# Attention's half transposes wait behind the value round, and TensorE multiplies x by x in five places

### Which function is being tuned?

```python
def _L0_conv_ref(x, w_qkv, rel_h, rel_w):      # halo attention: blocks of 8x8 queries, windows of 14x14 keys, 4 heads
    qkv = jnp.einsum('bchw,oc->bohw', x, w_qkv)
    q, k, v = jnp.split(qkv, 3, axis=1)
    ...
    k = jnp.concatenate([kh + rel_h, kw + rel_w], axis=-1).reshape(-1, WIN * WIN, d)
    sim = jnp.einsum('bid,bjd->bij', q, k)
    attn = jax.nn.softmax(sim, axis=-1)
    out = jnp.einsum('bij,bjd->bid', attn, v)
    ...
x = x + _L0_conv_ref(_gn(x), ...)    # attention
x = x + _L1_conv_ref(_gn(x), ...)    # deformable 3x3 convolution
x = x + _L2_conv_ref(_gn(x), ...)    # Fourier layer: rfft2, mixing of modes, irfft2, a small correction
x = x + _L3_conv_ref(_gn(x), ...)    # 1x1 and depthwise convolutions, products of 8x8 patch spectra
```

### Which lines change?

The first value round waits only for the copies of its own window. The waits of the half transposes come behind it, on an increment of a semaphore (`halves_begun`) that nothing else waits for. A new function, `keep_warm`, multiplies 128 columns of x by 512 columns of x into a PSUM bank whose content is overwritten or never read. It is called behind the value projection (5 times), before the first three steps of attention (3, 3, 2), before the Fourier layer's first wait (10), before its mixing (10), and before the last layer's first waits (12).

```diff
+def keep_warm(nc, bank, tile, n):
+
+    for _ in range(n):
+        nc.tensor.matmul(bank[:, 0:512], tile[:, 0:P], tile[:, 0:512], start=True, stop=True)
...
                     mm.then_inc(values_done, 1)
+                keep_warm(nc, spare, x_sb, 5)
...
-                def weigh(w, g, i, c, following):
+                def weigh(w, g, i, c):
...
-                        if following is not None:
-                            may_transpose(following, 1)
-                        else:
-                            wait(pe, even_ready, w, 2, 2)
-                            wait(pe, odd_ready, w, 2, 2)
+                        wait(pe, even_ready, w, 2, 2)
+                        wait(pe, odd_ready, w, 2, 2)
...
                     if there(w + (-1)):
-                        weigh(w + (-1), g, i - 1, 0, w if there(w) else None)
-                    elif there(w):
+                        weigh(w + (-1), g, i - 1, 0)
+                    if there(w):
                         may_transpose(w, 1)
-                    if there(w):
+                        pe.sem_inc(halves_begun, 1)
                         transposed(w, 1, s)
...
                 for w in range(-2, 2 * VSRING):
+                    keep_warm(nc, ov[1], x_sb, {-2: 3, -1: 3, 0: 2}.get(w, 0))
                     step(w, w // VSRING, w % VSRING)
...
+                keep_warm(nc, yps[0], x_sb, 10)
                 pe.wait_ge(loaded_first, 64)
...
+                keep_warm(nc, hps, x_sb, 10)
                 mix(0, 0)
...
+                keep_warm(nc, vps, x_sb, 12)
                 pe.wait_ge(const_in, 80)
```

More of the change, by code:

```diff
@@ L162, in stage_attention @@
             vps = [ctx.enter_context(nc.psum_tensor(f"ap_vps{i}", [P, 512], F)) for i in range(2)]
+            spare = ctx.enter_context(nc.psum_tensor("ap_spare", [P, 512], F))
             vrow = [ctx.enter_context(nc.sbuf_tensor(f"ap_vrow{i}", [P, 4, P], F)) for i in range(VROWSETS)]
@@ L276, in stage_attention @@
             normed, pt_ready, even_ready, odd_ready = sem("normed"), sem("pt_ready"), sem("even_ready"), sem("odd_ready")
-            pv_done, keys_ready, res_step = sem("pv_done"), sem("keys_ready"), sem("res_step")
+            pv_done, keys_ready, res_step, halves_begun = sem("pv_done"), sem("keys_ready"), sem("res_step"), sem("halves_begun")
             q_loaded = [sem("q_loaded0"), sem("q_loaded1")]
@@ L522, in step @@
                     if there(w + (-1)):
-                        weigh(w + (-1), g, i - 1, 1, None)
+                        weigh(w + (-1), g, i - 1, 1)
                 for w in range(-2, 2 * VSRING):
+                    keep_warm(nc, ov[1], x_sb, {-2: 3, -1: 3, 0: 2}.get(w, 0))
                     step(w, w // VSRING, w % VSRING)
```

### What did one profiled run look like?

One profiled execution on the slowest core, in us unless ns is written; L12 is line 12 of the kernel. 1 busy time (PEld: TensorE's weight loads), 2 busy tenths in 40 slices (PEclk: granted clock), 3 DMA queues, 4 the chain that ended last, 5 costly groups with the idle time before them and its releaser, 6 DMA issues. The chain is left out here.

```text
span 1997.3 us, 65788 instructions
## 1 busy us (share of the span) xinstructions
PE 1769.2 (89%) x25685; PEld 1198.2 (60%) x25685; DVE 1178.2 (59%) x2331; ACT 1064.8 (53%) x3473; POOL 912.6 (46%) x930
## 2 busy tenths in 40 slices
PE   5799999999999999679988888869778999999999
PEld 3665555555555555345555555538746767676766
DVE  5268888888888888415655565645464334433443
ACT  2478888888888888356666566511221122211221
POOL 0178888888888888445544444300002122211222
PEclk9879999999999999889999999989788999999999
DMA  4400000000000000146565565515002311121110
GB/s 164 155 20 29 28 24 28 28 24 28 28 24 29 28 25 24 37 125 162 153 171 156 147 162 140 149 31 102 23 16 61 68 41 46 38 65 42 46 38 17
DMA packets 165112, 136.01 MB, mean 68 GB/s; under 512 B 92143, under 2 KB 148437, under 8 KB 164872
## 3 DMA queue, kind: packets, MB, share of 16 engines
q1 hardware_dynamic: 159175, 127.58, 24.3%
q0 software_dynamic: 3840, 4.94, 0.9%
q10 hardware_dynamic: 1920, 1.03, 0.2%
HBM read 74.01 MB, written 40.71 MB: 57 GB/s over the span
## 5 line engine op out<-in xcount | busy, mean ns | idle before, releaser
L349 POOL TENSOR_TENSOR at_probs<-at_probs,at_rs 128x784 f32<-128x784 f32 x288 | 429.9, 1493 | 139.2 <-DVE at_rs L372 139.2
L441 ACT ACTIVATE at_probs<-at_sc,at_nmx 128x196 f32<-128x196 f32 x1152 | 482.4, 449 | 7.1 <-DVE at_nmx L367 7.1
L367 DVE TENSOR_REDUCE at_nmx<-at_sc 128x4 f32<-128x784 f32 x288 | 280.4, 974 | 77.8 <-PE at_sc L467 77.6
L467 PE MATMUL at_sc<-at_kw,at_qw 32*128 32x196 f32 x2304 | 274.2, 358 | 9.9 <-POOL at_qw L338 7.0
L2046 POOL TENSOR_TENSOR fc_spo<-fc_prod 64x256 f32<-64x256 f32 x144 | 104.3, 724 | 384.8 <-DVE fc_prod L2105 379.4
L441 ACT ACTIVATION_READ_ACCUMULATOR at_probs<-at_sc,at_nmx 128x1 f32 x1152 | 266.2, 231 | 0.0
L503 PE MATMUL at_ov<-at_pts,at_vs 98*32 98x256 f32 x2304 | 185.6, 393 | 62.8 <-ACT at_pts L433 42.9
L381 DVE COPY at_pts<-at_pt 98x512 f32<-98x512 f32 x288 | 195.5, 679 | 65.6 <-PE at_pt L487 58.4
L433 ACT COPY at_pts<-at_pt 98x512 f32<-98x512 f32 x288 | 173.9, 604 | 99.3 <-PE at_pt L487 96.1
L2188 PE MATMUL fc_qps<-fc_wk,fc_xs 99*128 99x128 f32 x1728 | 210.4, 280 | 16.7 <-DMA fc_xs<-fc_xp 16.7
L2188 PEld LDWEIGHTS fc_qps<-fc_wk,fc_xs 99*128 99x128 f32 x1728 | 202.7, 195 | 32.0 <-issue 28.7
(11 more groups left out here) (165 smaller groups left out, 2684.3 us busy)
## 6 DMA issues: line engine op xcount, KB each, us to landing
fc_xs<-fc_xp SPq DMA_DIRECT2D x140, 120.0 KB
at_vs<-attention_values SPq DMA_DIRECT2D x288, 49.0 KB
near_corners<-dn_split SPq DMA_DIRECT2D x24, 486.0 KB
dn_stack<-near_corners SPq DMA_DIRECT2D x24, 432.0 KB
dn_patch<-near_pixels SPq DMA_DIRECT2D x24, 384.0 KB
dn_patch<-near_pixels SPq DMA_DIRECT2D x48, 192.0 KB
dn_offs<-near_maps SPq DMA_DIRECT2D x24, 243.0 KB
attention_values<-ap_vrow SPq DMA_DIRECT2D x21, 256.0 KB, 2.4
```

Of the source, the lines that this page charges most:

```text
L349: nc.gpsimd.tensor_tensor(probs[s][p][:, :, :, :], probs[s][p][:, :, :, :], rs[s][:, 2 * p:2 * p + 2, :].unsqueeze(3).broadcast_to([P, 2, ...
L367: nc.vector.tensor_reduce(nmx[s][:, 2 * p:2 * p + 2, :], sc[p][:, :, 0:2 * NK].rearrange("p b (j k) -> p b j k", j=2), AX.X, ALU.max, nega ...
L441: nc.scalar.activation(probs[s][p][:, b, j, :], sc[p][:, b, NK * j:NK * j + NK], ACT.Exp, bias=nmx[s][:, 2 * p + b, j:j + 1], accum_out=su ...
L467: mm = nc.tensor.matmul(sc[p][:, b, NK * j:NK * j + NK], qw[s][r, 2 * j:2 * j + 2, :], kw[s][r, :], start=True, stop=True)
```

### How long did it take before?

| What | Value |
|---|---|
| Median of three runs | 2057.72 us |
| The profiled execution's own time | 1999.13 us |
| Its span | 1997.3 us |
| Mean granted TensorE clock | 0.959 |
| TensorE busy | 1769.2 us (89%) |
| VectorE, ScalarE, GpSimd busy | 1178.2, 1064.8, 912.6 us |

### Did it help?

Faster: a run takes 3.9% less time than it did.

The changed kernel takes 1948.67 us, the median of ten runs (1939.56 to 1970.11), against 2049.66 us (2011.39 to 2060.04) for ten runs of the kernel before. The ratio is 0.9609, with a 95% interval of 0.9548 to 0.9669. The plain medians lie 101 us apart. The two profiled executions differ by 44.9 us only (spans of 1997.3 and 1952.4 us): the profiled execution of before, at 1999.13 us, was faster than all ten timed ones.

The account below looks back on a forecast made before the run. The prediction took TensorE to set the pace in steady attention, almost full but for one pause per window. Its terms, 49 + 13 - 2 = 60 us saved, led to 1998 us, with a range of 1966 to 2034 us.

Parts of the forecast that it names:

- the pause: In each attention window, before the value round: TensorE idles 0.39 us; 0.35 us saved in some 141 windows, 49 us.
- the slow start: At attention's start: granted clock of 0.57, 197 matmuls in 25 us against 282 later; added multiplications win back some 7.5 us.
- the late multiplications: In the mixing stretch (granted clock 0.77) and at the starts of the two last stages: may give back 6 us.
- the later stages: The mixing stretch and the starts of the two last stages, where added multiplications may give back 6 us.
- multiplications that outlast their pause: Added multiplications, meant to stand in pauses of TensorE, that run longer than these: a cost of 2 us.
- The way to the other side: Before the half transposes: separate instruction drains TensorE, weights not loaded ahead, 0.4 to 0.6 us per window; about 2065 us.

### Why was the prediction right, and where its sizes were off?

**The main cause.** Letting the first value round start without the half transposes' waits took a pause of about 0.4 us out of each of attention's windows. That counts twice. At full clock each window became 4.49 us long in place of 4.92, which over some 142 windows is 61 us. And in the three profiled executions without the pauses (the changed kernel, the moved waits with no multiplications, and the changed kernel without its three late groups) TensorE's granted clock didn't fall in attention's windows once it stood at 1.00, where the kernel before lost some 17 us to each of up to five falls. The moved waits with no multiplications took 1983.01 us against 2054.47 (ratio 0.9683), most of the gain of the whole change (0.9609).

**The direction and the mechanism were right.** The prediction said that the value round doesn't read the copies it waited for, that the moved waits would be met by the time TensorE came to them, and that ScalarE had room to follow. The pause before the value round went from 62.8 to 0.3 us, and ScalarE's idle time before its second copy from 0.59 to 0.19 us in the windows shown. The forecast of 1998 us was 0.971 of the 2057.72 us known then; the measured ratio is 0.961. As a plain time, the median of 1948.67 us lies below the range that was given (1966 to 2034), with its before at 2049.66 us. Some of the nearness is luck: the terms that were missing or too small (the falls, the pause, the slow start) and the one that was too good (the late multiplications) pulled in opposite directions.

**The pause was under-sized.** The prediction counted 0.35 us for 141 windows, 49 us. The window shortened by 0.43 us, slightly more than the 0.39 us that TensorE showed as idle, and the term was 61 us. The 62.8 us that TensorE had stood still before the value rounds, which the prediction quoted, was the better figure.

**The falls of the clock were missing.** The sum went by the one profiled execution of before, whose clock stood at 1.00 in all the later windows. That execution took 1999.13 us, while the three timed ones took 2033.87 to 2060.04, so it was not a typical one, and the table of times showed it. Profiled again, the same kernel took 2113.08 us with five falls. The ten timed executions behind the median of 2049.66 us have no clocks on record; 21 others of the same kernel, timed beside the variants, had mean clocks of 0.897 to 0.944, with 0.93 in the middle, between the 0.959 of the first profile and the 0.895 of the second. Between these two, the second had 263 us more at half clock and took 102 us more in attention, 0.39 us for each. If the ten were like the 21, a straight line between the two profiles gives about 120 us at half clock more than the first one, and 120 x 0.39 = 47 us. This is an estimate, and it closes most of the gap between the 44.9 us of the profiled pair and the 101 us between the medians.

**That the falls hang on the pauses is shown by filling them.** With the waits in their old place and the added multiplications, the clock fell three times in the windows of the profiled execution. One useless product put into each pause, at an unchanged window of 4.93 us, removed the falls, and attention took 53.3 us less. All four executions with the product had mean clocks of 0.962 or more; without it one of four did, and the others lay at 0.927 to 0.952. Nor is it the window's length: with windows of about 5.3 us the clock fell where a pause was left and stayed at 1.00 where three products filled it. The section "A second HAM failure mode: psum-queue depth-cycling" of the page "TensorE: Matmul & The Clock Gate" in the Trainium skill tells of a kernel whose small idle gaps between groups of matmuls make the clock swing between its two levels; the traces here agree, with pauses of 0.39 us and levels of 0.50 and 1.00. Two things stay open. Every way of closing the pause also gave TensorE more work for each us, so the standing still and the smaller amount of work are not told apart. And nothing here shows what decides when a fall comes: one of the two profiles of the kernel before had none after its start, and pauses twice as long (0.83 us, one execution) brought no more falls.

**The multiplications at attention's start were worth more than forecast, the late ones less.** The prediction put 7.5 us on the slow start and 6 us on the later stages, less 2 us for multiplications that outlast their pause. The prediction counted the start from 100 us on, but the clock stood at half from attention's first scores on, at 89 us. This lasted 32 us in the profiled kernel before and cost about 12 us of time (attention became 72.8 us shorter in the profiled pair, and 61 us of that are the windows'). In the kernel with the moved waits and no multiplications it lasted 98 us; there attention took 39 us longer than in the changed kernel, in one execution of each. Two of the three late groups outlasted their pauses. In the kernel before, TensorE's timeline has these lines (`ff_tps` are the Fourier layer's first transposes, `fb_mps` its mixing):

```profile
1349.87 2.37 PE L1674 MATMUL ff_tps<-fo_ident,ff_rows 128*96 128x128 f32 x10 [15.32 <-DMA fo_ch<-in_ch]
...
1413.79 29.31 PE L1838 MATMUL fb_mps<-fo_zst,fb_wst 128*32 128x32 f32 x512 [11.56 <-DVE fo_zst L1794]
```

and in the kernel after (line 33 is `keep_warm`):

```profile
1284.42 10.35 PE L33 MATMUL ff_yps<-x_sb 128*128 128x512 f32 x20 [10.40 <-PEq L700]
1294.60 1.91 PE L1681 MATMUL ff_tps<-fo_ident,ff_rows 128*96 128x128 f32 x16
...
1357.93 11.13 PE L33 MATMUL fb_hps<-x_sb 128*128 128x512 f32 x20 [9.28 <-PEq L1556]
1368.99 6.22 PE L1845 MATMUL fb_mps<-fo_zst,fb_wst 128*32 128x32 f32 x106
```

The multiplications could begin only when the stage was entered, 10.4 and 9.3 us into the pause, and then took 10 to 11 us. The Fourier layer's start moved back by 5.3 us and the mixing by 8.8 us. (The third late group, before the last layer, fitted: that pause went from 17.2 to 17.4 us.) The mixing didn't get faster for the multiplications ahead of it: its 512 products took 29.3 us before and 29.2 us after. In the kernel before, its first 4 us still ran at half clock, and the windows view has no fewer products there than at full clock, 39 in 2 us against 179 in 10:

```profile
1416.00:1418.00 2.00, 2.00 (x39) 2.00 (x38) 0.34 (x2) 0.26 (x1) 0.00 (x0) 0.50 0.00 0
1420.00:1430.00 10.00, 10.00 (x179) 10.00 (x178) 7.11 (x42) 3.14 (x3) 0.00 (x0) 1.00 0.01 2
```

The step that failed was to count the whole pause as free and to take a stretch with a low clock for one that the clock bounds; of that stretch's half-clock time only some 4 us lay within the mixing. A kernel without the three late groups reached a ratio of 0.9503 (0.9398 to 0.9608), which is not told apart from the 0.9609 of the whole change. In its profiled execution the Fourier layer's first half ran mostly at half clock and took 80 us in place of 53.7; in four others without these groups it took 52.0 to 55.3 us. So the groups cost some 14 us in the two pauses and may at times save more, and which is larger is not settled.

**The way to the other side didn't come.** It was that the separate instruction would make TensorE drain, at 0.4 to 0.6 us per window. The instruction does cost 0.44 us when TensorE has to wait at it: in a kernel with the waits on it but ahead of the value round, that round began 0.58 us after the copy, against 0.14 us in the kernel before. Behind the value round the waits are met while that round still runs, and the half transposes follow it with no gap.

**The 11.4 us that the deformable convolution lost are not shown to be the change's.** No code of that stage changed, and over the nine profiled executions of the kernel before, the changed one and its variants it took between 510 and 538 us.

### What carries over to other kernels?

A wait should stand right in front of the instruction that needs it; one round earlier, it stops work that doesn't need it. In a loop that TensorE bounds, count a short regular pause twice: once as idle time, and once for the chance that the clock falls, and compare the mean clock of several executions before trusting one profile. Multiplications that only hold the clock up belong into a pause that is measured from where they can begin, and in front of work that the clock really bounds.

### What had not been expected of the hardware

- With pauses of 0.39 us in every 4.92 us the granted clock fell to 0.50 for 44 to 46 us at a time. In two executions the falls came 136 to 138 us apart, in a third not at all after the start. With pauses of 0.83 us in every 5.36 us three such falls began 181 and 331 us apart, with one of some 4 us between the last two.
- A TensorE that showed as busy for 90.00 of 90 us had a granted clock of 0.50 throughout. At attention's start the clock came back to 1.00 after 98 us in this execution, of the moved waits alone, and after 32 and 72 us in two of the kernel before. The section "What's actually happening" of the page "TensorE: Matmul & The Clock Gate" in the Trainium skill says that activity releases the throttle; here the busy time of the profile alone doesn't tell when.
- With the waits on a separate increment of a semaphore the next products began 0.58 us after the awaited copy, with the waits on the products themselves 0.14 us after it.
- The mixing's products of 32 columns ran no slower at half clock: 39 in 2.00 us at a granted clock of 0.50, and 179 in 10.00 us at 1.00.
